# Ones and mask matmuls over all 128 rows, and the sums of a quad at other places of a round

### What is the reference?

```python
x = _layernorm(x + _L0_attn_ref(x, ...))               # narrow "self": 16 heads of 8, windowed
x = _layernorm(x + _L0_xattn_ref(x, ctx, ctx, mask))   # narrow "cross": 16 heads of 8, 154 keys, masked
x = _layernorm(x + _L0_ffn_ref(x, ...))                # light and heavy attention, 8 heads of 64
x = _layernorm(x + _L1_attn_ref(x, ...))               # causal by frames, 16 heads of 64
x = _layernorm(x + _L1_xattn_ref(ctx, x, ...))         # latent, 16 heads of 64
x = _layernorm(x + _L1_ffn_ref(x, ...))                # 8 experts, two of them per token
```

### Which lines change?

Two constants change: `ones_all` (128 x 128 ones, read by 32 rows at a time) becomes `ones_of` (four 128 x 128 matrices, each with ones in one group of 32 rows and zeros elsewhere), and `neg100` has -100 in row 0 alone. With them the ones matmuls of "dots" and the mask matmuls of the cross scores read all 128 rows. The ones matmuls now open the accumulation of their bank and the products of keys and queries follow. The four sums of a self quad get new marks, and what follows them (take sums, untangle, turn out, end, end2, and the start of cross) later ones. The 20 unread matmuls of 384 columns at the start of a turn become 16 of 512, and each score item of the first quad gets one more ahead of it.

```diff
-        ones_all = sb("ones_all", [P, P], BF16)
+        ones_of = sb("ones_of", [P, 4, P], BF16)
...
-        sums_at = {"self": ((1, 5.8), (1, 7.6), (1, 10.8), (2, 1.0)), "cross": ((1, 10.5), (2, 1.2))}
+        sums_at = {"self": ((1, 8.4), (1, 11.4), (2, 2.4), (2, 5.4)), "cross": ((1, 10.5), (2, 1.2))}
...
             if g % 2:
-                beside_put(n + 2, 1.9, "take sums", st, n)
+                beside_put(n + 2, 5.5 if st is self_ else 1.9, "take sums", st, n)
                 if n < len(quads) - 1:
-                    beside_put(n + 2, 3.5, "untangle", st, n)
+                    beside_put(n + 2, 7.2 if st is self_ else 3.5, "untangle", st, n)
             if g == 3 and n < len(quads) - 1:
-                beside_put(n + 2, 6.1, "turn out", st, j)
-                beside_put(n + 2, 8.4, "end", st, j)
-                beside_put(n + 2, 11.2, "end2", st, j)
+                late = 2.9 if st is self_ else 0
+                beside_put(n + 2, late + 6.1, "turn out", st, j)
+                beside_put(n + 2, late + 8.4, "end", st, j)
+                beside_put(n + 2, late + 11.2, "end2", st, j)
                 if st is self_:
-                    beside_put(n + 3, 1.4, "features", cross, j)
-                    beside_put(n + 3, 3.4, "prep", cross, j)
+                    beside_put(n + 3, late + 1.4, "features", cross, j)
+                    beside_put(n + 3, late + 3.4, "prep", cross, j)
...
-                dve.memset(ones_all[:, :], 1.0)
+                dve.memset(ones_of[:, :, :], 0.0)
...
+                dve.memset(neg100[0:1, :], -100.0)
                 for r in range(4):
-                    dve.memset(neg100[32 * r:32 * r + 1, :], -100.0)
+                    dve.memset(ones_of[32 * r:32 * r + 32, r, :], 1.0)
...
-                    def warm():
-
-                        for n in range(20):
-                            pe.matmul(sums_bank[:, 0:3 * P], ident_bf[:, :], m_win[:, :, :].rearrange("p a c -> p (a c)"), start=True, stop=True)
+                    def unread(bk, n):
+
+                        for _ in range(n):
+                            pe.matmul(bk[:, :], ident_bf[:, :], ones_of[:, :, :].rearrange("p r c -> p (r c)"), start=True, stop=True, skip_group_check=True)
...
                         banks = ring_slot("quad score", n, item)
+                        if n == 0:
+                            unread(banks[0], 1)
...
                             if st is cross:
-                                mm = pe.matmul(banks[h][:, 0:2 * C], neg100[own, :], mask_bf[own, j, :, :].rearrange("p a c -> p (a c)"),
+                                mm = pe.matmul(banks[h][:, 0:2 * C], neg100[:, :], mask_bf[:, j, :, :].rearrange("p a c -> p (a c)"),
                                                start=False, stop=True, skip_group_check=True)
...
                         tiles = st.dot_packs[pack]
-                        for e, (k, c0, q0, q1) in enumerate(tiles):
+                        q0, q1 = tiles[0][2], tiles[-1][3]
+                        for h in range(2):
+                            pe.matmul(banks[h][:, 0:q1 - q0], ones_of[:, 2 * pair + h, :], crests[:, n % 2, q0:q1], start=True, stop=True, skip_group_check=True)
+                        for k, c0, q0, q1 in tiles:
                             for h in range(2):
                                 own = slice(32 * (2 * pair + h), 32 * (2 * pair + h) + 32)
-                                pe.matmul(banks[h][:, c0:c0 + q1 - q0], k_quads[own, n % 4, k * P:(k + 1) * P], q_quads[own, n % 4, q0:q1],
-                                          start=(e == 0), stop=True, skip_group_check=True)
-                        q0, q1 = tiles[0][2], tiles[-1][3]
-                        for h in range(2):
-                            own = slice(32 * (2 * pair + h), 32 * (2 * pair + h) + 32)
-                            mm = pe.matmul(banks[h][:, 0:q1 - q0], ones_all[own, :], crests[own, n % 2, q0:q1], start=False, stop=True, skip_group_check=True)
+                                mm = pe.matmul(banks[h][:, c0:c0 + q1 - q0], k_quads[own, n % 4, k * P:(k + 1) * P], q_quads[own, n % 4, q0:q1],
+                                               start=False, stop=True, skip_group_check=True)
                         mm.then_inc(dots_filled, 1)
...
                         elif what == "warm":
-                            warm()
+                            unread(sums_bank, 16)
```

### What does the profiler show before the change?

How to read it: one execution, slowest core, us unless ns; L and a number is a source line. 1 busy time by engine, 2 the same in 40 slices (tenths; PEclk the granted TensorE clock), 3 DMA queues, 4 the chain that set the end, 5 groups by cost and what they waited for, 6 DMA issues and landing times. The chain is left out here.

```text
span 2472.4 us, 33928 instructions
## 1 busy us (share of the span) xinstructions
PE 2116.3 (86%) x11528; PEld 1074.2 (43%) x11528; DVE 1378.9 (56%) x3748; ACT 1097.1 (44%) x2500; POOL 574.1 (23%) x1029
## 2 busy tenths in 40 slices
PE   7878777899989899889968887778999898899898
PEld 2223345545544444446522233454454444444465
DVE  4344486454665765665533444954545567656654
ACT  2334443354554554552123344443545545545521
POOL 2221131132322322230022211312323223322300
PEclk7557778899999999999965589798999999999999
DMA  3000000010001000000030000000100010000000
GB/s 102 1 1 1 1 1 1 1 41 1 1 1 52 1 1 1 1 1 1 5 107 1 1 1 1 1 1 3 39 1 1 1 52 1 1 1 1 1 1 9
DMA packets 24411, 27.05 MB, mean 11 GB/s; under 512 B 2885, under 2 KB 20398, under 8 KB 23726
## 3 DMA queue, kind: packets, MB, share of 16 engines
q1 hardware_dynamic: 24238, 24.83, 3.2%
HBM read 23.77 MB, written 1.05 MB: 10 GB/s over the span
## 5 line engine op out<-in xcount | busy, mean ns | idle before, releaser
L1864 POOL TENSOR_SCALAR probs<-probs,rden 128x666 f32<-128x666 f32 (+4 forms) x672 | 431.3, 642 | 1156.1 <-DVE rden L1620 1151.7
L1356 ACT ACTIVATE probs<-psum,negmax 128x666 f32<-128x666 f32 (+4 forms) x672 | 405.2, 604 | 649.1 <-DVE negmax L1607 646.9
L1607 DVE TENSOR_REDUCE negmax<-psum 128x1 f32<-128x666 f32 (+4 forms) x672 | 391.0, 583 | 220.5 <-PE psum L1036 98.6
L1047 PE MATMUL psum<-ident,probs 128*128 128x128 f32 (+1 forms) x2368 | 355.8, 284 | 112.6 <-ACT probs_t L1365 45.4
L1072 PE MATMUL psum<-probs_t,v_arena 128*64 128x512 f32 (+4 forms) x1664 | 334.4, 504 | 45.0 <-ACT probs_t L1365 31.6
L1047 PEld LDWEIGHTS psum<-ident,probs 128*128 128x128 f32 (+1 forms) x2368 | 252.0, 138 | 253.0 <-issue 172.5
L1615 DVE COPY probs_t<-psum 128x512 f32<-128x512 f32 (+2 forms) x320 | 193.3, 604 | 172.8 <-PE psum L1047 172.8
L1034 PE MATMUL psum<-kp,qx 128*128 128x128 f32 (+3 forms) x832 | 269.5, 417 | 13.9 <-ACT probs L1356 11.9
L1547 DVE TENSOR_REDUCE peaks<-psum 128x4 f32<-128x616 f32 (+2 forms) x160 | 150.5, 946 | 210.5 <-PE psum L886 115.8
L1365 ACT ACTIVATE probs_t<-psum 128x512 f32<-128x512 f32 (+4 forms) x384 | 199.6, 520 | 81.6 <-PE psum L1047 75.9
L1031 PE MATMUL psum<-kp,qx 128*128 128x512 f16 (+1 forms) x1024 | 187.7, 306 | 2.9 <-ACT probs L1356 2.9
(11 more groups left out here) (252 smaller groups left out, 2744.5 us busy)
## 6 DMA issues: line engine op xcount, KB each, us to landing
w_b<-in_w_e SPq DMA_DIRECT2D x4, 1024.0 KB, 7.0
w_b<-in_w_qkv SPq DMA_DIRECT2D x2, 1536.0 KB, 9.6
w_a<-in_w_kv SPq DMA_DIRECT2D x2, 1024.0 KB, 6.1
x_t<-in_x_t SPq DMA_DIRECT2D x4, 256.0 KB, 2.9
x<-in_x SPq DMA_DIRECT2D x4, 256.0 KB
w_a<-in_w_kvl SPq DMA_DIRECT2D x2, 512.0 KB, 4.6
w_b<-in_w_o SPq DMA_DIRECT2D x2, 512.0 KB, 10.5
w_a<-in_w_ql SPq DMA_DIRECT2D x2, 512.0 KB, 3.6
```

The source lines that it names most:

```text
L1047: mm = pe.transpose(bk[0:n, c:c + P], probs_of(st, ug, t)[:, k0:k0 + n], ident[:, :])
L1356: act.activation(probs_of(st, ug, st.tile(t)), score_slot(st, n)[:, 0:w], ACT.Exp, bias=negmax[:, ug % 2, t:t + 1], accum_out=den[:, ug % ...
L1607: dve.tensor_reduce(negmax[:, ug % 2, t:t + 1], score_slot(st, n)[:, 0:st.keys[st.tile(t)]], AXX, ALU.max, negate=True).then_inc(max_ready ...
L1864: pool.tensor_scalar(pr, pr, rden[:, ug % 2, t:t + 1], 1.0, ALU.mult, ALU.mult).then_inc(probs_ready.sem, 1)
```

### What were the times without the change?

| | |
|---|---|
| time, median of 3 runs | 2469.66 us (2469.38 to 2489.09) |
| the profiled execution: its own time, span of the profile | 2474.05 us, 2472.4 us |
| TensorE (PE) busy | 2116.3 us, 86% |
| VectorE (DVE) busy | 1378.9 us, 56% |
| ScalarE (ACT) busy | 1097.1 us, 44% |
| GpSimd (POOL) busy | 574.1 us, 23% |

### Faster or slower?

Run time went down by 4.3%.

| | before | after |
|---|---|---|
| time, median (of 4 runs each) | 2469.52 us | 2367.59 us (2360.92 to 2378.14) |
| ratio | | 0.9573, 95% interval 0.9509 to 0.9636 |
| the profiled execution: its own time, span | 2474.05 us, 2472.4 us | 2373.48 us, 2371.9 us |
| mean granted clock of the profiled execution | 0.892 | 0.949 |

A forecast was written before the change was run, and what follows sets the result against it. TensorE, mostly at 1.2 GHz, was taken as the limit in the narrow stages; 45 us per turn, 90 in all, cut to some three quarters, gave 2470 - 70 = 2400 us, between 2350 and 2480; faster by over 1% at 0.70.

The forecast's parts named there:

- the self rounds of the narrow stages, not the rest, would give the time: Head of each turn: TensorE limits at granted clock 0.54; holding near 1.00 gives back 45 us per turn, 90 in all.
- The forecast was 45 us per turn: Self rounds: if the clock holds near 1.00, 40 us become 27, over 140 us of self rounds per turn.
- the cross rounds come out about even: Cross rounds, already at clock 1.00 from 228 to 232 us: no net gain or loss expected.
- the clock was low because most of the work lay on 32 rows, with the wait as a second reason: Self rounds: 128-row work brings clock 1.00; the wait for GpSimd's cut, 21.2 us per turn, loses it again.
- the sign that the prediction named: Self rounds, 44 to 46 us: unbroken matmuls at clock 0.50, so being busy is not enough.
- spreading the sums over the round would feed the clock: Self rounds: the change spreads the 128-row sums over the round, listed among what should hold the clock; no separate size.
- 128-row ones and masks add 32 us per turn at 1.2 GHz: Ones and masks, cross rounds included: paired ones lose their shared pass, about 32 us per turn, half at 2.4 GHz.
- the forecast's share: Wider ones in the self rounds: 2.1 us more per self round at 1.2 GHz, half of it at 2.4 GHz.
- a faster TensorE would leave 6 us of waits in each 40 of before: Self rounds: a faster TensorE uncovers 6 us of waits for VectorE and ScalarE in each 40 us.
- the term before it: Cost of wider ones and masks: about 32 us per turn at 1.2 GHz, half of it at 2.4 GHz.
- about 20 us of the gain would be lost where the clock still falls: Whole kernel: some three quarters of the 90 us taken, since the clock still falls in places; 70 us gain.
- the clock might stay at 1.2 GHz, for 2492 us: Strongest counter-case: 32 us more per turn against 21 us of wait, 2470 + 22 = 2492 us; no chance of its own.

### Why was the prediction right, and where its steps missed?

The main cause of the 102 us is that the first sum of each self quad no longer waits for GpSimd's cut. It stood in TensorE's list right behind the products that it is made from, before GpSimd could have cut them. So TensorE idled 2.0 to 3.0 us in each of the 16 self rounds, 42 us in the two turns, and at the latest 1.4 us behind each of these waits its clock stood at 1.2 GHz. With that one sum alone put back to its old place, the changed kernel took 2441.8 us instead of 2367.6: 74 us of the 102.

- That the self rounds of the narrow stages, not the rest, would give the time, and by the granted clock: right. The eight self rounds of a turn went from 156.3 and 154.5 us to 113.2 and 101.7, at a clock of 0.58 before and of 0.85 and 0.97 after. The forecast was 45 us per turn if the clock held; measured were 43.1 and 52.8. The forecast reckoned with 140 us of self rounds per turn, some 15 too few.
- That the cross rounds come out about even: right, 233.1 us before and 227.2 after, both turns together. Counted at 2.4 GHz, their matmuls took 22.9 us more, and the time by which 1.2 GHz lengthened them fell by 22.4.
- That the clock was low because most of the work lay on 32 rows, with the wait as a second reason: in time, the order of the two was the other way. With the new places of the sums and 32-row ones, the kernel took 2396.4 us, 0.966 of before; with the 128-row matmuls and the old places, 2435.7 us, 0.984. Both raise the clock, by about as much: the time that 1.2 GHz added in the self rounds fell by 51 us with the new places alone and by 59 with the 128 rows alone. In the kernel before, the clock was at 1.2 GHz already when eleven of the 16 waits began; with the 128 rows and the old places, when three did. But the places also take 39 us of idle time away (the rows 5), while the wider matmuls cost some 32 to 40 us of passes. And the sign that the prediction named, unbroken matmuls at 0.50 from 44 to 46 us, was half made of sums, which read all 128 rows.
- That spreading the sums over the round would feed the clock: not what helps. With the four sums of a quad bunched after the cut, the kernel took 2361.0 us. What counts is that none stands ahead of the cut.
- That 128-row ones and masks add 32 us per turn at 1.2 GHz, about 16 at 2.4 GHz: too low. The matmuls, counted at 2.4 GHz, took 36.5 us more in the self rounds of both turns and 22.9 more in the cross rounds, 30 per turn. In the self rounds it was 18 per turn, where the forecast's share was 8.4 (2.1 us a round, halved, eight times). A pair of 384 columns took 0.43 us instead of 0.17, not twice as long but two and a half times.
- That a faster TensorE would leave 6 us of waits in each 40 of before: too high. That makes 42 us in both turns, and all idle time left in the self rounds was 15.8. This and the term before it, some 20 us too low in the self rounds, err in opposite directions and largely cancel; that is luck.
- That about 20 us of the gain would be lost where the clock still falls: right in size. In the changed kernel the low clock still added 20.4 us to the self rounds. The gain was 102 us and not 70 by the rest: self rounds that were longer before than reckoned, fewer waits after, and 5.9 us in the cross rounds.
- That the clock might stay at 1.2 GHz, for 2492 us: it did not. Even with the sums at their old places, the 128-row matmuls brought it to 0.77 and 0.82.

The page of the Trainium skill "TensorE: Matmul & The Clock Gate", in the section on HAM oscillation, describes waits for transfers, of some 3 to 5 us, after which the next group of matmuls starts at the low clock. The trace agrees in part, and for shorter waits: after one of 2.04 us the clock went from 1.00 to 0.50, and six microseconds of unbroken matmuls ran at or near it; but of the 14 waits of this length that began at 1.00 in that run, with the first sum alone put back, four left the clock there.

What stays open: the time that is due to the 128 rows, given the new places, is about 1% (2396.4 against 2367.6 us), and the two ratios' intervals (0.959 to 0.973 and 0.951 to 0.964) overlap; the clock of the runs (0.916 to 0.929 and 0.948 to 0.956) does not overlap. The numbers of the self rounds come from one execution of each kernel, and the clock of one turn scatters (0.85 and 0.97 in the changed kernel). No run put the ones behind the products again or took back the 16 unread matmuls at the start of a turn.

### What carries over to other kernels?

Where TensorE runs its list in order, an item that waits for another engine can cost twice: the wait itself and the low clock that often follows, here 26 us of idle time and 47 us of low clock for one wait of 2 us in each of 16 rounds. Move it behind its producer first, and look at the granted clock beside the busy share. Widening cheap small matmuls for the clock's sake is worth trying only after that: it cost 32 us of passes here, and the time fell by about 1% beyond what the new places gave, with intervals that overlap.

### What did the runs show of the hardware?

- TensorE at full busy share is not TensorE at full clock. In the kernel before, unbroken matmuls ran from 42 to 56 us at 0.50, 6.3 of the 14 us on 32 rows. With the new places of the sums and 32-row ones, matmuls over 128 rows that nobody reads, added to every dots item, brought the mean clock from between 0.916 and 0.929 up to between 0.942 and 0.944, at no cost in time.
- Two matmuls on different groups of 32 rows share a pass: a pair of 384 columns took 0.17 us at 2.4 GHz, and 0.43 us when each read all 128 rows, from the start of the pair to the start of what follows.
- The same wait does not always cost the clock. With one sum put back ahead of GpSimd's cut, TensorE idled 2.04 us in every self round; of the 14 waits that began at 1.00, ten saw the clock at 1.2 GHz within 6 us of their end, four did not.
